# Key projections interleaved with the chunks' combinations, and two ScalarE tables loaded by hand-placed operations

## The edit

TensorE and VectorE take the chunks one by one: the combination and addition of a chunk, then its key projection and its heads. The amount of work is the same. ScalarE gets two operations of one column each, a square root ahead of the first `norms` and an exponential after the last; each brings the load of its table to that place.

```diff
+            nc.scalar.activation(warm[:, 2:3], C["ones"][:, 0:1], ACT.Sqrt)
             for kind, c in QKV:
                 norms(kind, c)
                 if kind == "q" and c >= 1:
                     queries_out(c - 1)
+            nc.scalar.activation(warm[:, 3:4], C["ones"][:, 0:1], ACT.Exp)
             queries_out(NCH - 1)
...
-            dve_combined(1)
             heads("k", 0)
-            dve_combined(2)
-            heads("k", 1)
-            dve_combined(3)
-            heads("k", 2)
-            heads("k", 3)
+            for c in range(1, NCH):
+                dve_combined(c)
+                heads("k", c)
             heads("q", 0)
...
-            combine(0)
-            combine(1)
-            pe.wait_ge(s["wqkv"], 16)
-            projections("k", 0)
-            projections("k", 1)
-            combine(2)
-            combine(3)
-            projections("k", 2)
-            projections("k", 3)
+            for c in range(NCH):
+                combine(c)
+                if c == 0:
+                    pe.wait_ge(s["wqkv"], 16)
+                projections("k", c)
             projections("q", 0)
```

## What the kernel has to compute

```python
# block 1 (second of four): mixture of 32 experts, 4 per token
next_states = (next_states * router_weights[..., None]).sum(axis=1)
x = x + next_states
# block 2: paged attention, 8 query heads, 4 key heads of 32
q = einsum('btd,od->bto', x, Wq); k = einsum('btd,od->bto', x, Wk); v = einsum('btd,od->bto', x, Wv)
q = _rope(_rms(q, q_norm_scale), pos); k = _rope(_rms(k, k_norm_scale), pos)
k_blocks = k_blocks.at[blk, :, off, :].set(k); v_blocks = v_blocks.at[blk, :, off, :].set(v)
scores = einsum('bghtd,bgsd->bghts', qg, k_all) * SCALE    # window of 128 keys
p = softmax(where(allowed, scores, -inf)); o = einsum('bghts,bgsd->bghtd', p, v_all)
```

## Baseline

| | us |
|---|---|
| median of 3 runs | 940.87 |
| lowest, highest | 940.53, 940.97 |
| the profiled execution's own time | 937.33 |
| its span | 935.5 |
| TensorE busy in the span | 826.7 |
| VectorE busy | 568.0 |
| ScalarE busy | 345.4 |
| GpSimd busy | 351.4 |

### Profiler output for the unedited kernel

How to read it: one execution, slowest core, us unless ns; L and a number is a source line. 1 busy time by engine, 2 the same in 40 slices (tenths; PEclk the granted TensorE clock), 3 DMA queues, 4 the chain that set the end, 5 groups by cost and what they waited for, 6 DMA issues and landing times.

```text
span 935.5 us, 16409 instructions
## 1 busy us (share of the span) xinstructions
PE 826.7 (88%) x5234; PEld 660.5 (71%) x5234; DVE 568.0 (61%) x1668; ACT 345.4 (37%) x945; POOL 351.4 (38%) x357
## 2 busy tenths in 40 slices
PE   1999999986899999697468999999979979999997
PEld 1787777655688999586367888865456747777786
DVE  5656888665477877269768999472534344443343
ACT  3333443333233333022457888421533222221211
POOL 7300445356656676776423220000373003434000
PEclk9999999997999999799789999999989979999999
DMA  9326111787977543644778877001523003331232
GB/s 354 75 91 180 46 48 47 264 251 224 263 210 231 178 125 90 250 159 121 150 170 195 181 164 236 2 1 57 164 102 121 1 23 111 97 97 57 90 86 94
DMA packets 62562, 126.37 MB, mean 135 GB/s; under 512 B 17104, under 2 KB 41001, under 8 KB 59839
## 3 DMA queue, kind: packets, MB, share of 16 engines
q1 hardware_dynamic: 45007, 77.85, 27.9%
q0 software_dynamic: 16960, 45.35, 16.7%
q10 hardware_dynamic: 512, 2.13, 1.0%
HBM read 87.39 MB, written 43.30 MB: 140 GB/s over the span
## 4 chain that ended last, share of the span: by engine, by line
PE 58%; DVE 17%; DMA 8%; issue 5%; ACT 5%; SPq 4%; POOL 2%; DVEq 0%; POOLq 0%; ACTq 0%
PE ps L471 19%; PE ps L808 10%; PE ps L839 6%; PE ps L818 3%; DVE early L1975 2%; DMA big<-mid 2%; SPq L896 2%; PE ps L2300 2%; DVE work L1969 2%; DVE early L1963 2%; PE ps L829 2%; PE ps L2561 2%; PE ps L2316 2%; PE ps L2606 2%; POOL sent_d L910 2%
## 5 line engine op out<-in xcount | busy, mean ns | idle before, releaser
L910 POOL DMA_INDIRECT sent_d<-mid,slot_i x88 | 97.7, 1110 | 113.5 <-DVE mid L630 65.3
L852 ACT ACTIVATE early<-ps 128x256 f32<-128x256 f32 x134 | 51.5, 384 | 176.2 <-PE ps L818 176.2
L870 DVE TENSOR_TENSOR early<-early,ps 128x96 f32<-128x96 f32 (+1 forms) x134 | 37.3, 278 | 98.8 <-ACT early L858 82.1
L839 PE MATMUL ps<-early 96*128 (+1 forms) x346 | 97.1, 381 | 0.2
L901 POOL DMA_INDIRECT back_d<-early,mid x78 | 77.8, 998 | 36.2 <-issue 26.7
L505 DVE TENSOR_TENSOR hidl<-work,hidh 128x512 fp32r<-128x512 f32 (+1 forms) x56 | 38.7, 691 | 84.4 <-ACT hidh L498 84.4
L511 ACT ACTIVATE work<-ps 128x512 f32<-128x512 f32 (+1 forms) x56 | 33.4, 596 | 137.7 <-PE ps L471 137.6
L808 PE MATMUL ps<-big,early 128*128 x380 | 81.2, 336 | 3.4 <-DVE early L870 1.7
L901 POOL DMA_INDIRECT back_d<-big,mid x39 | 38.4, 984 | 113.7 <-DVE big L884 109.1
L808 PEld LDWEIGHTS ps<-big,early 128*128 128x128 f32 x380 | 68.2, 195 | 10.7 <-issue 5.8
L808 PE MATMUL ps<-early 128*128 x156 | 56.3, 485 | 4.6 <-ACT early L852 4.4
(11 more groups left out here) (438 smaller groups left out, 2008.1 us busy)
## 6 DMA issues: line engine op xcount, KB each, us to landing
mid<-sent_d SPq DMA_DIRECT2D x117, 130.0 KB
big<-back_d SPq DMA_DIRECT2D x8, 512.0 KB
mid<-back_d SPq DMA_DIRECT2D x8, 512.0 KB, 7.3
early<-back_d SPq DMA_DIRECT2D x16, 256.0 KB, 3.3
early<-early SPq DMA_DIRECT2D x18, 176.0 KB
big<-big SPq DMA_DIRECT2D x18, 176.0 KB
early<-in_w SPq DMA_DIRECT2D x3, 1024.0 KB, 11.8
big<-in_gate SPq DMA_DIRECT2D x1, 3072.0 KB, 10.7
```

The source lines that it names most:

```text
L839: last = nc.tensor.matmul(ps[:, 6 + j % 2, 0:D], L.hTb[j % len(L.hTb)][0:f1 - f0, h * P:(h + 1) * P], L.down[0:f1 - f0, h, bass.ds(owners[ ...
L852: nc.scalar.activation(L.yTb[b % ring_y], ps[:, b % 2, 0:2 * P], ACT.Copy).then_inc(s["turn_sb"], 1)
L870: nc.vector.tensor_tensor(L.hb[j % ring_h], L.sgb[j % 2], ps[:, 2 + j % 2, F:2 * F], ALU.mult)\
L910: nc.gpsimd.indirect_dma_start(out=sent_d, out_offset=bass.IndirectOffsetOnAxis(ap=L.slot_i[:, i:i + 1], axis=0), in_=L.rows[c][:, t, n, : ...
```

## Timing with the edit

Slower: a run takes 1.1% more time than it did.

The changed kernel took 950.7 us against 940.8 us, medians of ten runs each (942.31 to 957.32, and 934.13 to 941.99). The ratio is 1.0111, with a 95% interval of 1.0073 to 1.0148: slower, by 6.9 to 13.9 us. The ratios here are taken over the fast executions of both kernels, so they differ a little from the quotients of the medians. In a later comparison the same kernel took 948.79 us against 942.53 us, a ratio of 1.0065 (1.0029 to 1.0100). The two intervals overlap between 1.0073 and 1.0100.

A forecast was written before the change was run, and what follows sets the result against it. The prediction took the last query's end to bound GpSimd's gathers and the attention: keys and queries about 7 us later, 1 us taken off for less gather traffic, so 940.87 becomes 947.0 us, range 943.8 to 950.2.

The forecast's parts named there:

- The main cause: Key chunks: addition c+1 waits behind chunk c's heads, which need projection c; the keys end about 7 us later.
- a turn of the ring: Key chunks: addition 1.30, projection 3.47, square and copy 1.14, heads 3.96, plus 0.35 for hops between engines: 10.2 us.
- the projection's length: TensorE's key projection in each chunk's chain of waits: taken as 3.47 us.
- a forecast of 39.5: First addition's end (394.54 us) to the keys' end (about 434 us): three turns of 10.2 us and 8.8 more.
- The table load: ScalarE, chunk 0: the square root's load, 1.28 us, was in the way there alone; moving it takes it out.
- The exponential's load: ScalarE: hidden before the change, as ScalarE then still waited 2.65 us for VectorE.
- The part given back: Behind the keys: 1 us taken off, as GpSimd's scatters and first gathers slip less than the queries.
- a long gather of 14.12 us: GpSimd's gather behind the last query: may meet less traffic; the reason for taking 1 us off.
- the 6.1 us forecast for the whole: Whole kernel: last query about 7 us later, less 1 us, taking 940.87 to 947.0 us.
- The strongest way to the other side: Attention's start: bound by gathers, absorbing all 7 us, with the table load saved: 939.5 us; faster by over 0.2%: 0.07.

## Afterwards

### Why the prediction missed, though its main mechanism was right

I forecast 947.0 us, 943.8 to 950.2, and slower with a chance of 0.85. It came out slower, at 950.7 us, 0.5 us above the range. A second comparison gave a ratio of 1.0065, which on the 940.87 us of before is just 947.0. That match is in part luck: by the traces, one term of the sum was too short and another too small a saving, and the two errors nearly cancel.

**The main cause held.** The new order puts each addition to xT behind the heads of the chunk before on VectorE, while the next projection on TensorE waits for that addition. So addition, projection, square and heads of each chunk form one ring of waits. The stretch from the end of the first addition to the end of the key heads grew from 32.30 to 41.05 us, and to 44.22 in a second trace. The new order without the table operations gave a ratio of 1.0075 (1.0044 to 1.0105). In the same comparison, the changed kernel with VectorE's list put back alone, TensorE's left as changed, gave 1.0015 (0.9987 to 1.0043), and the stretch fell to 35.14 us. So 5.9 of the 8.75 us hang on VectorE's list, and TensorE's order costs the other 2.84. VectorE's new list with TensorE's old one wasn't run. The forecast took a turn of the ring to be 10.2 us; with an undisturbed projection it was 10.16.

**The step that failed: the projection's length.** The forecast took 3.47 us for every projection, from a trace in which TensorE came to the key projections with hardly a pause. The ring leaves TensorE idle for 2.86 us ahead of each. In the nine such gaps of three traces with the ring (two of the changed kernel, one without the table operations) the projection behind took 5.20 to 6.66 us in five and 3.5 to 3.7 in four; the mean granted clock was 0.55 to 0.70 in those five. That is 1.2 GHz for part or nearly all of the projection. With the three gaps filled by products that nobody reads, all three took 3.7 us and the stretch was 39.46 us, against a forecast of 39.5. So the term left out was 1.6 us in one execution and some 4.5 in another. The Trainium skill, page "TensorE: Matmul & The Clock Gate", section "Part 1: The HAM clock gate", lists two states of the array's clock, 1.2 and 2.4 GHz, and has them set by how busy the array has been recently; the traces agree, with 3.7 us at the full clock and 6.66 us at a mean of 0.55. How much of the 950.7 us this term is stays open: with the gaps filled the ratio was 1.0025 (0.9981 to 1.0069) against 1.0065 (1.0029 to 1.0100) for the change beside it, and the two intervals overlap. The spread of the times doesn't settle it either: after the change it was 15.0 us against 7.9 in the first comparison, but 14.7 against 14.2 in the second.

**The table load was no term at all.** The forecast said that the square root's load, 1.28 us, had been in the way of chunk 0's heads. It had been hidden: behind it ScalarE still waited for VectorE's sums, 1.77 us before and 0.98 us in the kernel with the new order and no table operations. With the table operations alone in the old kernel the stretch was 32.30 us, the same as before, at a ratio of 0.9994. The exponential's load was forecast as hidden, and that held. The page "ScalarE: Activation LUTs" of the Trainium skill, section "What ACT_TABLE_LOAD costs", gives about 1,283 ns for a load, and each load here took 1.28 us; what decided here was that the engine had that time to spare.

**The part given back was larger than the 1 us taken off.** In the two traces of the changed kernel the queries' part was 0.9 and 1.0 us shorter, and the attention 2.8 and 5.0 us. The forecast's reason was a long gather of 14.12 us that might meet less traffic. It did get shorter: from its issue to the first issue that waited for it, 14.96 us before and 11.76 in both traces. TensorE's longest wait for gathered rows fell from 6.15 to 2.77 us in the first of them. In the old kernel with only the queries held back by 7.5 us of VectorE's work, that wait fell to 3.62 us and the ratio was 1.0052 (1.0019 to 1.0084), 4.9 us. GpSimd's first gathers wait for the keys' rows and not for the queries, so a later start may find them further along; no run shows that this is the reason.

By the traces, then, the loss up to the end of the attention was 5.1 us and 5.9 us, less than the 6.1 us forecast for the whole. The measured times say 10.4 us in the first comparison and 6.1 in the second. What makes the rest in the first, and with it the 0.5 us above the range, stays open: no profile was of an execution as slow as the median there, and the attention took from 133.60 to 137.16 us in three traces of the same new order. Single traces are a weak guide to this sum: the trace of before is of an execution of 937.33 us, 3.5 us under its median, and with VectorE's list put back the loss up to the same point was 5.8 us in the trace, while the ratio says 1.4 us.

**The strongest way to the other side** was that the gathers bind the attention's start and absorb all of the delay, giving 939.5 us. The traces show a part absorbed, and the ratio of 1.0052 with the queries held back shows that not all of it is.

### What to carry to other kernels

When two engines feed each other chunk by chunk, write down what each waits for in its own list: if the step that releases the partner stands behind the work that needs the partner's last result, the two take turns and overlap almost nothing. Keep the releasing step one chunk ahead. Where a new order opens gaps in TensorE's work, add to the sum that the work behind them may run at the lower clock, as 1.5 to 2.9 us for each projection that does here, and widen the range for it. Look at what ends last before crediting a table load's removal: a load that the engine's own wait covers gives nothing.

### What the runs showed of the hardware

A gap of 2.86 us between bursts of some 3.7 us was followed by the lower clock in some executions and not in others, with the same program and the same gap: one projection of three in the first trace of the change, two of three in the second (one of these behind 3.25 us). Gaps of 1.38 to 1.45 us in the kernel with VectorE's list put back were followed by full clock each time. One shorter gap was not: in the old kernel with the queries held back, a combination behind 1.92 us took 5.44 us in place of 3.81, at a mean granted clock of 0.68.

An addition of 256 columns on VectorE with both inputs in SBUF took 0.42 us, and 1.49 us while GpSimd's pair sums ran, with its end 0.27 us behind theirs (in the old kernel with the table operations; 1.50 in the kernel before). In the changed kernel GpSimd stood at that moment (it waited 1.83 us for a DMA, until 407.57 us), and the same addition took 0.42. VectorE's chunk 0 heads took 5.8 us before and 3.9 in the changed kernel; 1.1 of these 1.9 us are this addition. The Trainium skill, page "SBUF — State Buffer", section "SBUF: two separate sides", states that an operation of VectorE with two inputs in SBUF and one of GpSimd that reads SBUF hold a shared pair of ports in turn, each for its whole length, which agrees with these ends; no run here moved GpSimd's sums alone to show it.
